# Expert rows turned on TensorE, three score banks, and a bias table in a graph attention layer with a routed expert layer

## The chip, the cores and the metric

One core of a Trainium2 chip runs the kernel. The metric is the device time of one execution in microseconds (us), as the median of several runs. A profiled execution has its own time and, inside it, a span from the first to the last instruction that the profiler records.

## What is computed

`x` is 4096 rows of 128, `adj` a 4096 x 4096 int32 matrix with about 0.2% ones. The layer is, cut to what matters:

```python
f = layernorm(x)
Qn, Kn = cos_normalize(f @ Wq.T), cos_normalize(f @ Wk.T)
att = softmax(where(adj > 0, Kn @ Qn.T, -9e15), axis=1)
prop = att @ f                      # a row without an edge keeps f
x = x + 0.5 * prop + 0.5 * f
g = layernorm(x)
logits = g @ Wg + bg + bias         # 8 experts, the best 2 of them, softmax over the 2
h = relu(einsum('td,edh->teh', g, W1) + b1)      # 256 hidden
y = einsum('teh,ehd->ted', h, W2) + b2
x = x + einsum('ted,te->td', y, combine)
```

## The kernel before

Every matrix product is made of fp16 and bf16 parts (a high half and a rest), three matmuls for one.

**Attention.** The 4096 rows are `C = 8` chunks of 512. A chunk takes `S = 16` steps `p`, each of 256 of the other rows; step `n = 16 c + p` runs from 0 to 127. `convert` (VectorE, L946) makes `noedge` from `adj_in` four steps ahead; SyncE loads `adj_in` in blocks of 2 MB, one for four steps (`load_adj`), and may load block `k` once `conv` says that block `k - 2` is converted. `scores(n)` (TensorE, L673 to L678) writes `ps_s[:, n % 2]`, two of 2 KB banks per step; `exps(n)` (ScalarE) makes `e_f` (Exp, L562) and `e_h` (L564) and `low(n)` (VectorE, L1018) the rest `e_l`; `attend(n)` (L734 to L738) adds to `ps_o`. In TensorE's order step `n` holds `scores(n + 2)`, then `attend(n)`. `exps(n + 1)` waits for `pv >= n`, since `e_f`, `e_h`, `e_l` have two buffers each; `low(n + 1)` stands in VectorE's step `n` behind whatever else that step has. At a chunk's end VectorE's `finish` reads `ps_o`, and TensorE waits for it ahead of `clear` (L845), which opens the next chunk.

**Routing.** Chunks 0 to 6 go through the experts by rows sorted to experts, in groups (0,1), (2,3), (4,5), (6). In the chunk after, VectorE and the others make residual, norm, gate and ranks at fixed `p`: transposes at 4, gate at 6, `weigh` at 9, `count` at 10, `route` (L1158 to L1190) at 11. `route` makes `idx` (where each row goes), `owner` (the expert of each tile of 128 rows) and `gw` (weights). GpSimd's `scatter(g)` (L483) sends the rows, 256 numbers each (high and low half), to `xs_rows` in DRAM, two indirect DMAs for each 128 rows. `xs_rows` are cleared first, by four DMAs that SyncE issues behind the first two blocks of `adj`.

**Tiles.** The groups have 23, 23, 23 and 15 tiles, 84 in all, of which 64 lie in the main loop (one for each step from step 53 with gaps, two for each in chunk 7) and 20 in the tail, steps 128 to 147. Four tiles are a piece. `load_rows` (SyncE) brings a piece into `xs` by a transposing DMA. `hidden` (TensorE, L756 to L758) loads the tile's expert from `owner` and makes the first layer in `ps_z`, in the tail in one of two banks of `ps_s`; ScalarE's `hidden` loads the same number and applies bias and Relu (L574), VectorE splits the result (L1025, L1027), `project` (TensorE, L769 to L776) makes the second layer in `ps_y` one step later; `evict` and `store_y` carry pieces to `ys_rows`. `gather` (GpSimd, L498) fetches `ys_rows` in the rows' own order into `yg`, two buffers, and `mix(v)` (VectorE, L1043) adds them: eight of the 14 in chunks 5 and 7, six in the dense stage.

**Dense stage.** Chunk 7 goes through all eight experts densely at the end: `dense_hidden(e)` (TensorE, L786 to L788), Relu and copy (ScalarE, L647, L652), `dense_low` (VectorE, L1213), `dense_project` (TensorE), `dense_mix` (VectorE, L1219), and `mix(8 + e - 1)` for `e` from 1 to 6. `store_out` writes the chunks.

## Time and profile before

| | us |
|---|---|
| median of 3 runs | 649.96 (649.25 to 651.3) |
| the profiled execution | 650.57 |
| its span | 648.6 |
| TensorE busy | 569.1 (88%) |
| VectorE busy | 490.3 (76%) |
| ScalarE busy | 385.2 (59%) |
| GpSimd busy | 199.5 (31%) |
| mean granted TensorE clock | 0.94 of full |

Busy time is time in which an engine has an instruction running; matmuls overlap, so their rows' lengths are more than the distance from one to the next, and a rate is read from the distances of starts. Times in rows are from the span's start. Engines in rows: PE is TensorE, DVE VectorE, ACT ScalarE, POOL GpSimd, SPq SyncE's queue.

### The profile page before, as it was taken

To read this page: it belongs to the slowest core of one execution; us is meant where nothing else is said; L and a number is where in the kernel's file an instruction comes from. 1 tells how busy PE (TensorE), PEld (TensorE's weight loads), DVE (VectorE), ACT (ScalarE), POOL (GpSimd) and SP (SyncE) were. 2 spreads that over 40 slices of the span, in tenths; PEclk is the share of its full clock that TensorE was granted. 3 is DMA by queue.
4 is the path that set the end of the run, shared out by engine and by line. 5 is a ranking of instruction groups with operands and counts; after the bars stand their busy time and mean duration, and the time that the engine had idled before them with its cause. 6 is when DMAs were issued, how large, how long until landed. Compare 5 with 4: busy or idle time off the path is not lost.

```text
span 648.6 us, 17704 instructions
## 1 busy us (share of the span) xinstructions
PE 569.1 (88%) x6566; PEld 432.4 (67%) x6663; DVE 490.3 (76%) x1133; ACT 385.2 (59%) x533; POOL 199.5 (31%) x186
## 2 busy tenths in 40 slices
PE   2466869999999899999999999999999988787972
PEld 2344557777777677777777777777777767565542
DVE  6989647787678867868788778887888786655574
...
GB/s 255 273 1 2 258 341 133 144 196 183 132 138 203 100 262 176 151 164 148 163 160 180 197 209 145 185 156 185 109 255 217 95 71 62 64 72 69 94 58 74
DMA packets 75459, 98.58 MB, mean 152 GB/s; under 512 B 25688, under 2 KB 56688, under 8 KB 75376
## 3 DMA queue, kind: packets, MB, share of 16 engines
...
## 4 chain that ended last, share of the span: by engine, by line
PE 59%; DVE 16%; issue 7%; ACT 6%; DVEq 5%; DMA 3%; POOL 2%; ACTq 0%; POOLq 0%
PE ps_o L734 7%; PE ps_s L678 7%; PE ps_o L738 7%; PE ps_o L736 7%; PE ps_s L673 6%; PE ps_s L676 6%; DVE e_l L1018 4%; PE ps_s L677 4%; PE ps_y L774 2%; POOL xt_yg L498 2%; DMA adj_in<-in_adj_dram 2%; ACT e_f L562 2%; ACT e_h L564 2%; PE ps_y L769 2%; PE ps_z L756 1%
## 5 line engine op out<-in xcount | busy, mean ns | idle before, releaser
L1018 DVE TENSOR_TENSOR e_l<-e_f,e_h 128x1024 bf16<-128x1024 f32 x128 | 158.5, 1239 | 72.7 <-ACT e_h L564 72.5
L562 ACT ACTIVATE e_f<-ps_s 128x1024 f32<-128x1024 f32 x128 | 131.0, 1023 | 117.8 <-PE ps_o L738 75.7
L734 PE MATMUL ps_o<-xa,e_h 128*128 128x129 f16 x1024 | 183.1, 223 | 7.4 <-DVE e_l L1018 7.3
L738 PE MATMUL ps_o<-xa,e_l 128*128 128x129 f16 x1024 | 183.1, 222 | 0.0
L736 PE MATMUL ps_o<-xl,e_h 128*128 128x128 bf16 x1024 | 182.8, 221 | 0.0
L564 ACT ACTIVATE e_h<-e_f 128x1024 f16<-128x1024 f32 x128 | 135.3, 1057 | 4.1
L734 PEld LDWEIGHTS ps_o<-xa,e_h 128*128 128x128 f16 x1024 | 100.8, 98 | 17.4 <-DVE e_l L1018 9.5
L736 PEld LDWEIGHTS ps_o<-xl,e_h 128*128 128x128 f16 x1024 | 101.4, 99 | 5.4
L673 PE MATMUL ps_s<-mask_i,noedge 128*128 128x128 bf16 x1024 | 99.7, 220 | 2.4 <-ACT kqh L544 2.4
L678 PE MATMUL ps_s<-kqh,kql 128*128 128x512 f16 x256 | 97.4, 380 | 4.9
L738 PEld LDWEIGHTS ps_o<-xa,e_l 128*128 128x128 bf16 x1024 | 100.9, 99 | 0.0
L946 DVE TENSOR_SCALAR noedge<-adj_in 128x1024 bf16<-128x1024 int32 x128 | 92.8, 726 | 9.5 <-DMA adj_in<-in_adj_dram 7.1
L676 PE MATMUL ps_s<-kqh 128*128 128x512 f16 x256 | 97.7, 382 | 0.0
L673 PEld LDWEIGHTS ps_s<-mask_i,noedge 128*128 128x128 bf16 x1024 | 73.6, 98 | 33.4 <-ACT kqh L544 2.6
L483 POOL DMA_INDIRECT xs_rows<-w_in,idx x56 | 65.8, 1175 | 97.0 <-issue 97.0
L498 POOL DMA_INDIRECT xt_yg<-ys_rows,idx x56 | 60.8, 1085 | 71.3 <-DVEq L1046 46.5
L459 POOL TENSOR_TENSOR rstd<-veps,half 128x4 f32<-128x4 f32 x8 | 10.2, 1280 | 214.8 <-DVE veps L1083 214.8
L574 ACT ACTIVATE w_in<-ps_z,b1c 128x128 f32<-128x128 f32 x128 | 40.0, 363 | 51.2 <-PE ps_z L758 50.9
L677 PE MATMUL ps_s<-kql,kqh 128*128 128x512 bf16 x163 | 62.3, 382 | 0.0
L678 PEld LDWEIGHTS ps_s<-kqh,kql 128*128 128x128 bf16 x256 | 25.1, 98 | 30.5 <-issue 0.6
L1025 DVE CAST w_in<-w_in 128x256 f16<-128x256 f32 x84 | 25.5, 304 | 23.8 <-ACT w_in L574 19.5
L1027 DVE TENSOR_TENSOR w_in<-w_in 128x256 bf16<-128x256 f32 x84 | 37.5, 446 | 6.3
...
## 6 DMA issues: line engine op xcount, KB each, us to landing
...
xs_rows<-w_in,idx POOLq DMA_INDIRECT x56
```

The source lines that it names most:

```text
L498: nc.gpsimd.indirect_dma_start(out=yg[:, v % 2, i, k, :], out_offset=None, in_=ys_d[g], in_offset=bass.IndirectOffsetOnAxis(ap=idx[:, k, t ...
L562: A.activation(e_f[:, u], ps_s[:, u], ACT.Exp, scale=SC).then_inc(e_ok, 1)
L564: A.activation(e_h[:, u], e_f[:, u], ACT.Copy).then_inc(eh_ok, 1)
L673: M.matmul(o[:, s * P:(s + 1) * P], noedge[:, bass.ds(n & (RING - 1), 1), s, b * P:(b + 1) * P].rearrange("p a j -> p (a j)"), mask_i[:], ...
L676: M.matmul(o, kqh[:, 1, j], kqh[:, 0, ch], start=False, stop=False, skip_group_check=True)
L677: M.matmul(o, kqh[:, 1, j], kql[:, 0, ch], start=False, stop=False, skip_group_check=True)
L678: mm = M.matmul(o, kql[:, 1, j], kqh[:, 0, ch], start=False, stop=True, skip_group_check=True)
L734: M.matmul(ps_o[:, s, 0:D + 1], e_h[:, u, w], tile(xa, j), start=False, stop=False, skip_group_check=True)
L736: M.matmul(ps_o[:, s, 0:D], e_h[:, u, w], tile(xl, j), start=False, stop=False, skip_group_check=True)
L738: mm = M.matmul(ps_o[:, s, 0:D + 1], e_l[:, u, w], tile(xa, j), start=False, stop=True, skip_group_check=True)
L946: V.tensor_scalar(noedge[:, bass.ds(n & (RING - 1), 1)].rearrange("p a s j -> p (a s) j"), adj_in[:, b, :, q * SW:(q + 1) * SW], 0, None, ...
L1018: V.tensor_tensor(e_l[:, u], e_f[:, u], e_h[:, u], ALU.subtract).then_inc(el_ok, 1)
```

## The change

- `load_rows` is a plain DMA into two buffers; TensorE's `turn_rows` makes two transposes for each tile into the bank `ps_t`, one step ahead (two in the tail), and ScalarE's `turned_rows` copies them to `xs_t`.
- The scores have three banks in a ring, of one half step each; Exp is done by halves, a step earlier; `e_h` and `e_l` have three buffers, and `low(n + 2)` stands at the end of VectorE's step `n`.
- In chunk 7 the two tiles of a step stand side by side in `ps_z`. In the tail the first layer rotates over three banks and `project` is two steps behind.
- `route` is cut into four parts in four steps. VectorE makes `owner_f` on all partitions and from it `bias_t`, each tile's bias, so that ScalarE loads no `owner`. TensorE loads `owner` one tile ahead in the tail.
- The clearing DMAs are 22, one in each step from 0.
- The gathers of groups 2 and 3 go to `yg_tail`, in `adj_in`'s storage, with no wait for `mixed`; their mixes are at `e` 0 to 5. The dense stage's first layer starts behind the last `project`.

```diff
+    LAG = 2
+    ER = 3
+    RP = 2
+    V_TAIL, V_ALL = FIRST_NT[2] // UNIT, sum(NT) // UNIT
...
+    def turned_at(n):
+        return [m for m in range(M_T) if STEP_OF[m] - (1 if STEP_OF[m] <= C * S else 2) == n]
+    TURN_OF = {m: n for n in range(STEPS) for m in turned_at(n)}
+    def projected(n):
+        return [m for m in range(M_T) if STEP_OF[m] + (1 if STEP_OF[m] < C * S - 1 else LAG) == n]
+    def evicted_at(n):
+        return [PIECE_OF[m] for m in projected(n + 1) if m + 1 == M_T or PIECE_OF[m + 1] != PIECE_OF[m]]
...
-        e_h = sb("e_h", [P, 2, PAIR * CH], F16)
-        e_l = sb("e_l", [P, 2, PAIR * CH], BF16)
+        e_h = sb("e_h", [P, ER, PAIR * CH], F16)
+        e_l = sb("e_l", [P, ER, PAIR * CH], BF16)
...
+        bias_t = sb("bias_t", [P, FB, M_T], F32)
...
-        xs = sb("xs", [P, PT, 2, PT * P], BF16)
+        xs = sb("xs", [P, RP, PT, 2 * D], F16)
...
+        ps_t = ps("ps_t", [P, CH], F32)
...
         unit_t_last = [unit_t[0], ps_z[:].bitcast(BF16)]
         y_of = [ps_o[:, 0:2, :].rearrange("p s (h d) -> p (s h) d", d=D), ps_y[:]]
-        z_tail = [ps_s[:, 1, 0:CH], ps_s[:, 1, CH:2 * CH]]
...
+        z_tail = [ps_s[:, b, :] for b in range(3)]
...
+        def z_of(m):
+            n = STEP_OF[m]
+            if n >= C * S:
+                return z_tail[n % 3]
+            i = tiles(n).index(m)
+            return ps_z[:, i * FB * P:(i + 1) * FB * P]
...
+        def yg_of(v):
+            return yg[:, v % 2] if v < V_TAIL else yg_tail[:, v - V_TAIL]
...
-                if j >= PT:
-                    sp.wait_ge(z_ps, PIECE_OF.index(j - PT + 1))
-                sp.dma_start_transpose(out=xs[:, j % PT, :, 0:n * P],
-                                       in_=xs_d[g][k * P:(k + n) * P, :]).then_inc(xs_in[j % PT], 16)
+                if j >= RP:
+                    sp.wait_ge(turned, PIECE_OF.index(j - RP + 1))
+                sp.dma_start(xs[:, j % RP, 0:n, :],
+                             xs_d[g][k * P:(k + n) * P, :].rearrange("(t p) d -> p t d", p=P)).then_inc(xs_in[j % RP], 16)
...
+            def clear_rows(i):
+                g, k, n = PIECE_AT[i]
+                sp.dma_start(xs_d[g][k * P:(k + n) * P, :].rearrange("(t p) d -> p t d", p=P),
+                             xs[:, 0, 0:1, :].broadcast_to([P, n, 2 * D])).then_inc(cleared, 16)
...
+                    sp.wait_ge(k2_set, 4)
+                if 0 <= n < N_P:
+                    clear_rows(n)
...
-                pool.wait_ge(idx_ok, g + 1)
-                pool.wait_ge(cleared, 16 * len(GROUPS))
+                pool.wait_ge(rows_ok, g + 1)
+                pool.wait_ge(cleared, 16 * N_P)
...
+                if g == 2:
+                    pool.wait_ge(conv, C * S)
...
-                    if v >= 2:
+                    if 2 <= v < V_TAIL:
...
+                if n >= 2:
+                    act.wait_ge(el_ok, n - 1)
+                if n >= ER:
+                    act.wait_ge(pv, n - ER + 1)
+                for b in range(PAIR):
+                    v = PAIR * n + b
+                    act.wait_ge(s_ps, v + 1)
+                    A.activation(e_f[:, n % 2, b * CH:(b + 1) * CH], ps_s[:, v % 3, :], ACT.Exp, scale=SC).then_inc(e_ok, 1)
+                act.wait_ge(e_ok, PAIR * (n + 1))
+                A.activation(e_h[:, u], e_f[:, n % 2], ACT.Copy).then_inc(eh_ok, 1)
+            def turned_rows(m):
+                act.wait_ge(turned, turned_at(TURN_OF[m])[-1] + 1)
+                if m >= PT:
+                    act.wait_ge(z_ps, m - PT + 1)
+                A.activation(xs_t[:, m % PT], xt_ps2[:, m % PT], ACT.Copy).then_inc(turned_ok, 1)
...
-                e = act.value_load(owner[0:1, m:m + 1], min_val=0, max_val=E_N - 1)
-                act.wait_ge(z_ps, m + 1)
+                act.wait_ge(z_ps, tiles(STEP_OF[m])[-1] + 1)
                 if m >= 2:
...
                     mm = A.activation(h_f[:, m % 2, f * P:(f + 1) * P], z[:, f * P:(f + 1) * P], ACT.Relu,
-                                      scale=1.0 / W_SCALE, bias=b1c[:, bass.ds(e * FB + f, 1)])
+                                      scale=1.0 / W_SCALE, bias=bias_t[:, f, m:m + 1])
...
-                        act.wait_ge(el_ok, n)
-                        act.wait_ge(pv, n)
-                    exps(n + 1, 1 - u)
+                if n < C * S - 2:
+                    exps(n + 2, (n + 2) % ER)
...
                 for m in tiles(n):
                     if m in FIRST_TILE:
-                        act.wait_ge(idx_ok, FIRST_TILE.index(m) + 1)
-                    hidden(m, z_tail[n % 2])
+                        act.wait_ge(bias_ok, FIRST_TILE.index(m) + 1)
+                    hidden(m, z_of(m))
+                for m in turned_at(n):
+                    turned_rows(m)
...
-                    o = ps_s[:, u, b * CH:(b + 1) * CH]
+                    v = PAIR * n + b
+                    if v >= 3:
+                        pe.wait_ge(e_ok, v - 2)
+                    o = ps_s[:, v % 3, :]
...
-            def hidden(m, z):
+            def turn_rows(m):
                 j, k = PIECE_OF[m], m - PIECE_OF.index(PIECE_OF[m])
+                if k == 0:
+                    pe.wait_ge(xs_in[j % RP], 16 * (j // RP + 1))
+                pe.wait_ge(turned_ok, turned_at(TURN_OF[m])[0])
+                for h in range(2):
+                    mm = M.transpose(xt_ps2[:, m % PT, h], xs[:, j % RP, k, h * D:(h + 1) * D], ident_h[:])
+                mm.then_inc(turned, 1)
...
-                e = pe.value_load(owner[0:1, m:m + 1], min_val=0, max_val=E_N - 1)
-                if k == 0:
-                    pe.wait_ge(xs_in[j % PT], 16 * (j // PT + 1))
-                hi = xs_h[:, j % PT, 0, k * P:(k + 1) * P]
-                lo = xs_l[:, j % PT, 1, k * P:(k + 1) * P]
+                owners[m] = pe.value_load(owner[0:1, m:m + 1], min_val=0, max_val=E_N - 1)
+            def hidden(m, z):
+                e = owners[m]
+                pe.wait_ge(turned_ok, m + 1)
+                hi, lo = xs_t[:, m % PT, 0], xs_t[:, m % PT, 1]
...
-                for m in tiles(n)[:1]:
-                    pe.wait_ge(h_ok, m)
-                    owners[m] = hidden(m, ps_z)
+                for m in tiles(n):
+                    load_owner(m)
+                for i, m in enumerate(tiles(n)):
+                    pe.wait_ge(h_ok, m - i)
+                    hidden(m, z_of(m))
...
-                attend(n, p, u)
-                for m in tiles(n - 1):
+                attend(n, p, n % ER)
+                for m in projected(n):
                     project(m, owners[m])
-                for m in tiles(n)[1:]:
-                    pe.wait_ge(h_ok, m)
-                    owners[m] = hidden(m, ps_z)
...
                 for m in tiles(n):
-                    pe.wait_ge(h_ok, m - 1)
-                    owners[m] = hidden(m, z_tail[n % 2])
-                for m in tiles(n - 1):
+                    if n == C * S:
+                        load_owner(m)
+                    pe.wait_ge(h_ok, m - 2)
+                    hidden(m, z_of(m))
+                for m in tiles(n + 1):
+                    load_owner(m)
+                for m in projected(n):
                     project(m, owners[m])
+                for m in turned_at(n):
+                    turn_rows(m)
...
+            for n in range(STEPS, STEPS + LAG):
+                for m in projected(n):
+                    project(m, owners[m])
+            pe.wait_ge(h_ok, M_T)
             dense_hidden(0)
-            for m in tiles(STEPS - 1):
-                project(m, owners[m])
-            pe.wait_ge(h_ok, M_T)
...
+            def low(n):
+                u = n % ER
                 dve.wait_ge(eh_ok, n + 1)
-                V.tensor_tensor(e_l[:, u], e_f[:, u], e_h[:, u], ALU.subtract).then_inc(el_ok, 1)
+                if n >= ER:
+                    dve.wait_ge(pv, n - ER + 1)
+                V.tensor_tensor(e_l[:, u], e_f[:, n % 2], e_h[:, u], ALU.subtract).then_inc(el_ok, 1)
...
-                V.tensor_tensor(upto[:], offs[:], used[:], ALU.add)
-                dve.drain()
-                V.tensor_tensor(past[:, 0:n_t, :], by_1[:, 0:n_t].unsqueeze(2).broadcast_to([1, n_t, E_N]),
-                                upto[0:1, :].unsqueeze(1).broadcast_to([1, n_t, E_N]), ALU.is_ge)
+                dve.drain()
+            def route_slots(g):
+                nt = NT[g]
...
+                dve.drain().then_inc(rows_ok, 1)
+            def route_tiles(g):
+                nt, n_t = NT[g], TILES[g]
+                V.tensor_tensor(upto[:], offs[:], used[:], ALU.add)
...
-                V.tensor_scalar(owner[:, FIRST_TILE[g]:FIRST_TILE[g] + n_t], owner_f[:, 0:n_t], float(E_N - 1), None,
-                                ALU.min)
+                V.tensor_scalar(owner_f[:, 0:n_t], owner_f[:, 0:n_t], float(E_N - 1), None, ALU.min)
+                dve.drain()
+                V.tensor_copy(owner[:, FIRST_TILE[g]:FIRST_TILE[g] + n_t], owner_f[0:1, 0:n_t])
                 dve.drain().then_inc(idx_ok, 1)
...
+                for f in range(FB):
+                    V.tensor_tensor(of_f[:, f, 0:n_t, :], past[:, 0:n_t, :],
+                                    b1c[:].rearrange("p (e f) -> p f e", f=FB)[:, f, :].unsqueeze(1).broadcast_to(
+                                        [P, n_t, E_N]), ALU.mult)
+                dve.drain()
+                V.tensor_reduce(bias_t[:, :, FIRST_TILE[g]:FIRST_TILE[g] + n_t], of_f[:, :, 0:n_t, :], AX_X, ALU.add)
+                dve.drain().then_inc(bias_ok, 1)
...
-                if n < C * S - 1:
-                    if n > 0:
-                        dve.wait_ge(pv, n)
-                    low(n + 1, 1 - u)
...
+                if c > 0 and p == ROUTE + 1 and ends_group(c - 1):
+                    route_slots(group_of(c - 1))
+                if c > 0 and p == ROUTE + 2 and ends_group(c - 1):
+                    route_tiles(group_of(c - 1))
+                if c > 0 and p == ROUTE + 3 and ends_group(c - 1):
+                    route_weights(group_of(c - 1))
                 if c in (5, 7) and p in (8, 10, 12, 14):
                     mix((c - 5) // 2 * 4 + (p - 8) // 2)
...
+                if n < C * S - 2:
+                    low(n + 2)
+                for m in tiles(n):
+                    hidden(m)
...
-                if 1 <= e < 7:
-                    mix(8 + e - 1)
+                if e < V_ALL - V_TAIL:
+                    mix(V_TAIL + e)
```

TensorE, one step of the tail in the kernel before (the first layer of a tile is L756 to L758, the second L769 to L776, `value_load` the TENSOR_LOAD; `w_in` is the storage of `w1_in`, in which the hidden layer lies):

```order
L756 ISA
L756 MATMUL ps_s<-xs,w1h 128x128
L757 MATMUL ps_s<-xs,w1h 128x128
L758 REGISTER_ALU
L758 MATMUL ps_s<-xs,w1l 128x128
L769 ISA
L769 MATMUL ps_y<-b_p,ones 128x128
...
L776 MATMUL ps_y<-w2h,w_in 128x128
L748 TENSOR_LOAD owner
L748 ISA x2
L756 ISA
L756 MATMUL ps_s<-xs,w1h 128x128
```

and in the changed kernel, where the second layer at this place is that of the tile two steps back, and `ps_t<-ident_h,xs` is the pair of transposes of a later tile:

```order
L825 REGISTER_ALU
L825 MATMUL ps_s<-w_in,w1l 128x128
L813 TENSOR_LOAD owner
L813 ISA x2
L835 ISA
L835 MATMUL ps_y<-b_p,ones 128x128
...
L842 MATMUL ps_y<-w2h,w_in 128x128
L806 MATMUL ps_t<-ident_h,xs 128x128 x2
L823 ISA
L823 MATMUL ps_s<-w_in,w1h 128x128
```

The owner's load now stands ahead of the second layer, for the next tile, and two matmuls of 128 columns have come in behind it.

ScalarE, one main-loop step with a tile, before (L562, L564 are `exps`, L574 the tile's two Relu):

```order
L562 ACTIVATE e_f<-ps_s 128x1024
L564 ACTIVATE e_h<-e_f 128x1024
L569 TENSOR_LOAD owner
L569 ISA x2
L574 ISA
L574 ACTIVATE w_in<-ps_z,b1c 128x128
L574 ISA
L574 ACTIVATE w_in<-ps_z,b1c 128x128
```

and in the changed kernel:

```order
L613 ACTIVATE e_f<-ps_s 128x512 x2
L615 ACTIVATE e_h<-e_f 128x1024
L631 ACTIVATE w_in<-ps_z,bias_t 128x128 x2
L622 ACTIVATE w_in<-ps_t 128x256
```

The exponential is in two halves, the load of the owner and its register work are gone, and one copy of 256 columns out of `ps_t` has come in at the end of the step.

VectorE, the routing of group 0 in the changed kernel (L1237 to L1246 are `route_rows`, L1255 to L1260 `route_slots`, L1266 and on `route_tiles`; before, the same work, L1158 to L1190, stands in one piece between two `e_l` rows):

```order
L1246 SCALAR_TENSOR_TENSOR dst_f<-offs,ps_z 128x64
L1019 TENSOR_SCALAR noedge<-adj_in 128x1024
L1094 TENSOR_TENSOR e_l<-e_f,e_h 128x1024
L1019 TENSOR_SCALAR noedge<-adj_in 128x1024
L1255 SCALAR_TENSOR_TENSOR tmp_r<-rk,dst_f 128x64
...
L1260 CAST idx<-slot_f 128x2x8
L1094 TENSOR_TENSOR e_l<-e_f,e_h 128x1024
L1019 TENSOR_SCALAR noedge<-adj_in 128x1024
L1266 TENSOR_TENSOR upto<-offs,used 128x8
```

Each of four consecutive steps now holds one part of the routing, and the indices (`idx`) are written in the second of them.


## Rows read from the trace of the kernel before

**Rows 1.** Windows: stretch, us; busy us per engine (instructions); granted clock; DMA share; GB/s.

```profile
303.00:361.00 58.00, 57.17 (x733) 45.28 (x744) 48.09 (x113) 38.70 (x56) 17.32 (x15) 1.00 0.52 161
568.00:578.00 10.00, 8.01 (x60) 5.30 (x58) 6.03 (x21) 2.50 (x8) 1.04 (x1) 0.50 0.31 74
```

**Rows 2.** The chain of waits in time: the `clear` that opens chunks 0, 1, 2, 7.

```profile
74.15 0.53 PE ps_o L845 x2
...
131.55 0.60 PE ps_o L845 x2
...
183.33 0.60 PE ps_o L845 x2
...
486.96 0.53 PE ps_o L845 x2
```

**Rows 3.** Timeline, TensorE: two bare steps open (L673); `project` opens in two tile steps.

```profile
82.19 0.39 PE L673 MATMUL ps_s<-mask_i,noedge 128*128 128x128 bf16 x4
...
85.30 0.39 PE L673 MATMUL ps_s<-mask_i,noedge 128*128 128x128 bf16 x4
...
304.05 0.22 PE L769 MATMUL ps_y<-b_p,ones 3*128 x1
...
308.08 0.22 PE L769 MATMUL ps_y<-b_p,ones 3*128 x1
```

**Rows 4.** Timeline, VectorE, step 4 of chunk 0.

```profile
93.69 0.69 DVE L946 TENSOR_SCALAR noedge<-adj_in 128x1024 bf16<-128x1024 int32 x1 [7.13 <-DMA adj_in<-in_adj_dram]
```

**Rows 5.** Timeline, TensorE: `attend` of step 44 opens; `attend` of 122, 123, 127 ends.

```profile
224.59 0.23 PE L734 MATMUL ps_o<-xa,e_h 128*128 128x129 f16 x1 [1.74 <-DVE e_l L1018]
...
524.10 0.22 PE L738 MATMUL ps_o<-xa,e_l 128*128 128x129 f16 x1
...
529.75 0.22 PE L738 MATMUL ps_o<-xa,e_l 128*128 128x129 f16 x1
...
557.98 0.22 PE L738 MATMUL ps_o<-xa,e_l 128*128 128x129 f16 x1
```

**Rows 6.** Timeline, TensorE: the first two of 16 transposes of 128 columns.

```profile
71.35 0.22 PE L701 MATMUL ps_y<-ident_h,e_h 128*128 128x128 f16 x1
71.41 0.22 PE L702 MATMUL ps_z<-ident_b,e_l 128*128 128x128 bf16 x1
```

**Rows 7.** Timelines, GpSimd and TensorE: first and last of 16 scatters of group 0; tile 0.

```profile
222.35 1.20 POOL L483 DMA_INDIRECT xs_rows<-w_in,idx  x1 [23.93 <-issue]
...
245.60 1.54 POOL L483 DMA_INDIRECT xs_rows<-w_in,idx  x1 [0.30 <-issue]
...
254.30 0.23 PE L756 MATMUL ps_z<-xs,w1h 128*128 128x128 f16 x1
```

**Rows 8.** Groups of instructions on ScalarE: shapes, count, busy us, mean ns, idle before.

```profile
L564 ACT ACTIVATE e_h<-e_f 128x1024 f16<-128x1024 f32 x128 | 135.3, 1057 | 4.1
L562 ACT ACTIVATE e_f<-ps_s 128x1024 f32<-128x1024 f32 x128 | 131.0, 1023 | 117.8 <-PE ps_o L738 75.7 <-DVE e_l L1018 29.1 <-issue 12.9
L574 ACT ACTIVATE w_in<-ps_z,b1c 128x128 f32<-128x128 f32 x128 | 40.0, 363 | 51.2 <-PE ps_z L758 50.9
L647 ACT ACTIVATE e_f<-ps_s,b1c 128x512 f32<-128x512 f32 x16 | 10.8, 677 | 6.3 <-PE ps_s L788 6.3
```

**Rows 9.** Timeline, TensorE: `project` opens for tiles 64 and 83 of 84.

```profile
565.35 0.28 PE L769 MATMUL ps_y<-b_p,ones 3*128 x1
...
607.44 0.23 PE L769 MATMUL ps_y<-b_p,ones 3*128 x1
```

**Rows 10.** Timeline, VectorE, dense stage: `dense_mix(0)`, two `dense_low`, the last `mix`.

```profile
612.40 1.12 DVE L1219 SCALAR_TENSOR_TENSOR base<-ps_o,cw,base 128x128 f32<-128x128 f32 x4
...
617.80 1.29 DVE L1213 TENSOR_TENSOR e_l<-e_f,e_h 128x512 bf16<-128x512 f32 x2 [0.17 <-issue]
...
621.81 1.29 DVE L1213 TENSOR_TENSOR e_l<-e_f,e_h 128x512 bf16<-128x512 f32 x2 [0.26 <-issue]
...
641.11 1.44 DVE L1043 SCALAR_TENSOR_TENSOR base<-xt_yg,gw,base 128x128 f32<-128x128 f32 x4 [1.73 <-DMA xt_yg<-ys_rows,idx]
```

133 lines of the change are left out of this document (67 added, 66 removed).

## The prediction

> **What bounds the kernel now.** I read the windows first, then the chain of waits, then timelines where the chain changes. In the middle TensorE is busy 57.2 of 58.0 us at the full clock, VectorE 48.1 and ScalarE 38.7; in the tail it is busy 8.0 of 10 us at half clock, and no engine is full [rows 1]. The chain meets one `clear` per chunk: chunk 0 takes 57.4 us, chunk 1, which has no tiles, 51.8 us [rows 2]. A bare step is 3.11 us from `scores` to `scores`; with a tile it is 4.03 [rows 3], so a tile costs 0.92. TensorE runs such steps without a gap, so only TensorE's own work and the few stops of the main loop can move it. Three stretches follow different rules: main loop (TensorE's rate), tail (latency from engine to engine), dense stage (VectorE and the gathers).
>
> The sum is made against the profiled execution, 650.6 us with a span of 648.6; the median shown is 0.6 lower.
>
> **Main loop, what goes.**
> - Chunk 0: VectorE waits 7.13 us for a block of `adj` [rows 4], which was issued behind four clearing DMAs. Now each clearing is 1/22 of the bytes and that block is ahead of all of them. Chunk 1 less its transposes and gate (0.8) is 51.0; 57.4 - 51.0 = 6.4 saved. Bound below: if clearing and `adj` still meet, 3.
> - Group 0's `route` holds `low`, and TensorE's `attend` waits 1.74 us [rows 5]. With `low` two steps ahead and `route` in four parts this goes: 1.7.
> - Chunk 7 has the same, dearer, as VectorE does two tiles per step. From its `clear` at 486.96 [rows 2] to the end of `attend(127)` at 557.98 [rows 5] are 71.0 us. Its work at the bare rate: 15 steps x 3.11 = 46.7, plus `clear` and one `attend` 1.8, less the two `scores` that steps 126 and 127 no longer have (1.75 each) 3.5, plus transposes, gate and count 1.1, plus 16 tiles' worth x 0.92 = 14.7: 60.8. So 10.2 us are stops; one is plain, 5.65 us between the ends of `attend` 122 and 123 [rows 5], a stretch with half the expert work of a full one. Third bank, third buffer and the split routing take away the order that makes them; I take 9, since VectorE keeps its load. Bound below 3 (only the one plain stop).
>
> What is late next is TensorE's own work. `low(n + 2)` ends about 4.8 us after step `n` opens (`scores` 1.75, two halves of Exp, `e_h` 1.06, then 1.2), and is wanted 8 us after; even VectorE's routing parts of 1.5 us fit.
>
> **Main loop, what comes.**
> - Two transposes for each of 64 tiles. Transposes of 128 columns start 0.06 us apart [rows 6]: 64 x 2 x 0.056 = 7.2 us, all on the path.
> - The scatter of group 0 starts later, since `idx` is in `route_slots`, one step behind `route_rows`, and VectorE's step itself now begins some 1.4 us later against TensorE's: 3.3 us together. The 16 scatters go from 222.35 to 247.1 [rows 7], the load takes about 3, and TensorE now needs the rows at the end of step 52, 2.0 us ahead of the 254.30 at which tile 0 starts [rows 7] (`scores` lies between), and gets there 1.9 sooner as the stop of step 44 is gone. 222.35 + 3.3 + 24.8 + 1.2 (landing) + 3 = 254.7 against about 250: 4.7 us of a stop, once. Bounds 0 and 7. The other groups have over 35 us for it.
> - ScalarE gets two halves of Exp in place of one, and a copy. By its rows [rows 8]: 2 x 0.68 + 1.06 + 2 x 0.36 + 0.47 (256 columns, between 0.363 at 128 and 0.677 at 512) = 3.6 us, against a tile step of 4.03 + 0.11 = 4.15. It is hidden, with half a microsecond to spare.
> - The bias table, some 2 us of VectorE for each group, and the 22 small clearings cost nothing while VectorE has the 10 us of 58 idle that the windows show [rows 1]; were that gone, 4 x 2 = 8 us. The removed `owner` loads of ScalarE ran ahead of its waits: nothing.
> - Plain loads in place of transposing ones: SyncE issues them up to five steps ahead; no gain, no loss.
>
> Net: -6.4 - 1.7 - 9 + 7.2 + 4.7 = -5.2.
>
> A price speaks against this change. The rows have transposes 0.056 us apart in a stream, each hidden behind the next. The Trainium skill, "VectorE: DVE Perf Modes", section "The three transpose paths", gives 390 ns for a 128x128 on TensorE. By that, if each pair were to wait for itself, 64 x 0.78 = 50 us would stand where 7.2 stands, and the kernel would be slower, about 675. The pair is followed by `scores`, which needs nothing of it, so I go by the row.
>
> **Tail.** From the end of `attend(127)` at 557.98 to the last `project`, which opens at 607.44 and takes 0.6, are 50.0 us; the cadence is (607.44 - 565.35) / 19 = 2.2 us per tile [rows 9], as `project` of a tile waits for ScalarE and VectorE right after it. Two steps of lag and three banks loosen that. Then the longest engine counts. TensorE at half clock: 15 matmuls x 0.107 + 0.15 of address work = 1.75. ScalarE: 0.73 + 0.47 = 1.2. VectorE: 6.03 us in 10 [rows 1] at 2.2 us each is 1.33. I take 1.75: 22 steps (20 and the lag) x 1.75 = 38.5, plus 1.2 at the start, 39.7: -10.3. Bounds of the cadence 1.4 (VectorE alone, TensorE at full clock) and 2.2 (nothing gained).
>
> **Dense stage.** Its first layer used to start ahead of the last `project`, 607.44 + 0.6 to `dense_mix(0)` at 612.40 [rows 10] being 4.4 us; now the whole chain of some 7 us follows: +2.6. From `dense_mix(0)` to the last `dense_mix` (641.11 + 1.44 + 1.4) were 31.5 us. One expert with a mix takes VectorE 4.01 us (617.80 to 621.81), and later ones more, as their `mix` waits for gathers [rows 10]. Now the gathers of group 2 lie under the tail (16 x 1.3 = 21 us of 40) and those of group 3 need 10 us from the tail's end, ahead of their mixes. So: 2.8 (no `dense_low`) + 5 x 4.0 + 2.5 + 1.2 = 26.5: -5.0. Net -2.4; bounds -5 and 0.
>
> **Sum:** 650.6 - 5.2 - 10.3 - 2.4 = 632.7, less 0.6: **632**.
>
> **Rivals.**
> - *Fast tail.* With the waits gone TensorE could stay at the full clock, at which it enters the tail; then 1.4 us per tile, 7.7 less: 624. For it: the middle, busy all the time, is at 1.00 [rows 1]. Against: at 1.4 us its work is 1.04, three quarters. By the Trainium skill, "TensorE: Matmul & The Clock Gate", section "Part 1: The HAM clock gate", half rate is the default and activity lifts it; the trace agrees at both ends, and the case between is open.
> - *Slow tail.* Eviction of `ps_y` between pieces, VectorE's norm and gate of chunk 7 and the transposes' own round trip keep 2.2 us: +9.9, 642.
> - *VectorE is the cause in chunk 7.* Then its stops stay but for the plain one: 3 in place of 9, +6: 638.
> - *ScalarE becomes the bound, slower than before.* Its copy at a step's end waits for TensorE's transposes, and the next Exp is behind it. If waits between its five instructions bring its step from 3.6 to 4.8 or so, TensorE waits 0.65 in 46 single-tile steps and 9 double ones: 55 x 0.65 = 36, 668. The point is 0.33 us per step (18 / 55), that is ScalarE at 4.5. For it: all its work with tiles is in one order. Against: the rows leave 0.5 us, and Exp now starts with a half.
>
> **How the numbers follow.** Forecast 55%, fast tail 17%, slow tail 14%, VectorE in chunk 7 8%, ScalarE 6%. What a measurement here can tell from no change is about 0.3%, 2 us. From 618 (fast tail with no stop at group 0: 624 - 4.7, less 1) to 644 (slow tail with bounds) more than 8 in 10 lie. All but the last case are faster; of its 6%, 4 are slower and 2 may end level, so faster 0.94, same 0.02, slower 0.04.
>
> **What would show it.** Right: chunk 0 near 51 us from `clear` to `clear`; tile steps of 4.15; one stop of TensorE of some us ahead of the transposes of tile 0; chunk 7 near 64; `project` to `project` in the tail 1.75 at half clock; dense experts 4.0 apart on VectorE, with no DMA wait ahead of `mix`. Wrong: tile steps over 4.3, with `scores` waiting for Exp (ScalarE); repeated waits of the transposes for `xs`; a tail at 2.2.

## The result: 0.45% faster, and the profile after

The changed kernel takes 647.98 us (median of 10 runs, 644.85 to 649.07), the kernel before 650.54 on the same chip (10 runs, 649.25 to 651.42): ratio 0.9955, 95% interval 0.994 to 0.9971. The forecast of 632 (618 to 644) was wrong. The profiled execution took 648.08 us, with a span of 646.3 us against 648.6.

First the `clear` of each chunk and the end of `attend(127)`, from the timeline of TensorE in the changed kernel; they answer to [rows 2] and the last of [rows 5].

```profile
74.42 0.38 PE L911 MATMUL ps_o<-zero 1*128 1x512 f16 x1
...
124.80 0.60 PE L911 MATMUL ps_o<-zero 1*128 1x512 f16 x2
...
175.93 0.60 PE L911 MATMUL ps_o<-zero 1*128 1x512 f16 x2
...
228.68 0.60 PE L911 MATMUL ps_o<-zero 1*128 1x512 f16 x2 [1.24 <-DVE base L1140]
...
296.46 0.60 PE L911 MATMUL ps_o<-zero 1*128 1x512 f16 x2
...
364.11 0.60 PE L911 MATMUL ps_o<-zero 1*128 1x512 f16 x2
...
427.03 0.60 PE L911 MATMUL ps_o<-zero 1*128 1x512 f16 x2
...
494.56 0.60 PE L911 MATMUL ps_o<-zero 1*128 1x512 f16 x2
...
565.11 0.22 PE L795 MATMUL ps_o<-xa,e_l 128*128 128x129 f16 x1
```

The differences, and the same for some kernels of the experiments (chunk 7 runs to the start of the last matmul of `attend(127)`, 0.2 us ahead of its end, in both kernels as in the prediction; the tail from there to the last `project`, whose 0.6 us are in it; then the rest of the span):

| us | chunk 0 | 1 | 2 | 3 | 4 | 5 | 6 | 7 | tail | rest |
|---|---|---|---|---|---|---|---|---|---|---|
| before | 57.5 | 51.8 | 54.2 | 60.2 | 63.9 | 61.1 | 64.2 | 71.1 | 50.1 | 40.6 |
| changed | 50.4 | 51.1 | 52.7 | 67.8 | 67.6 | 62.9 | 67.5 | 70.6 | 44.2 | 37.0 |
| e1_early | 50.4 | 51.1 | 52.7 | 66.4 | 66.1 | 61.6 | 66.2 | 67.8 | 43.9 | 37.0 |
| e2_early_slots | 50.4 | 51.1 | 52.6 | 62.7 | 65.6 | 61.6 | 65.4 | 67.4 | 45.1 | 37.9 |
| e15_best5 | 50.4 | 51.1 | 51.5 | 62.9 | 65.1 | 61.6 | 65.5 | 66.0 | 43.0 | 36.9 |

So the early chunks gave 9.3 us, the chunks 3 to 6 took back 16.4, chunk 7 gave 0.5, the tail 5.9 and the dense stage 3.6: together 2.9 us less, of which the spans show 2.3, since the part ahead of the first `clear` took 0.3 more and the rest is rounding. That part wanders from 71.7 to 74.7 us between the profiles of all kernels here, so stages are compared, not ends.

The windows that answer to [rows 1], 58 us of the middle and 10 of the tail: TensorE is no longer full in the middle (56.2 of 58, before 57.2).

```profile
313.60:371.60 58.00, 56.17 (x712) 42.88 (x711) 46.39 (x114) 40.11 (x71) 18.91 (x18) 1.00 0.50 175
570.00:580.00 10.00, 8.08 (x82) 6.23 (x82) 7.59 (x28) 4.42 (x14) 1.20 (x1) 0.83 0.39 106
```

**Where TensorE now stands in the main loop.** Timeline, VectorE, steps 4 and 5 of chunk 4, with TensorE's next `hidden` behind it:

```profile
315.41 1.23 DVE L1094 TENSOR_TENSOR e_l<-e_f,e_h 128x1024 bf16<-128x1024 f32 x1
316.55 0.68 DVE L1178 TENSOR_TENSOR kql<-ps_z,kqh 128x512 bf16<-128x512 f32 x1
```

```profile
318.15 0.23 PE L823 MATMUL ps_z<-w_in,w1h 128*128 128x128 f16 x1 [0.24 <-issue]
```

`transposed` (L1178) reads `ps_z`, which TensorE's transposes filled at 313.49; it stands at the start of VectorE's step 5, and so behind `low(n + 2)` of step 4 (L1094). TensorE's `hidden` of step 5 needs the same bank, waits, and only then loads its expert number. (ScalarE's copy of the same bank, which `transposed` needs too, was over at 315.86; in all of the chunks 3 to 7 it ended some 0.8 us or more ahead of `low`, and VectorE went from `low` to `transposed` without a gap.) Step 5 costs 0.56 us more than its instructions in this chunk. A bare interval between the ends of two `attend` is 3.1 us, a tile 1.05 with its transposes; what is over that sum in an interval I call excess. At steps 5, 7 and 11, where `hidden` follows a reading of `ps_z`, the excess of chunks 3 to 7 is 12.1 us together (6.0, 1.2 and 4.9). Not all of that is new: at step 123 (step 11 of chunk 7) the kernel before stood at the same hand-over. There the last reading of `ps_z` by `route` (VectorE) and TensorE's `hidden` behind it were, by the timelines of the kernel before:

```profile
533.96 0.19 DVE L1167 SCALAR_TENSOR_TENSOR dst_f<-offs,ps_z 128x32 f32<-128x32 f32 x1
```

```profile
535.33 0.29 PE L756 MATMUL ps_z<-xs,w1h 128*128 128x128 f16 x1 [2.42 <-issue]
```

The trace names "issue"; by the code TensorE waits there for that reading and then loads its expert number. The interval took 8.7 us before, where its instructions come to 5.0, and 7.7 in the changed kernel, where they come to 5.2.

**Step 52.** The stops of TensorE in the changed kernel from 230 to 260 us (the view of waits: us in total, times, longest), and VectorE and GpSimd at the place (timelines):

```profile
PE ps_z L894 <- DVEq L1172: 3.8, 1, 3.8
PE ps_z L823 <- issue: 0.7, 1, 0.7
```

```profile
244.30 1.12 DVE L1170 TENSOR_SCALAR xc<-base,mv,rstd 128x128 f32<-128x128 f32 x4 [5.12 <-POOL rstd L502]
```

```profile
217.67 1.59 POOL L526 DMA_INDIRECT xs_rows<-w_in,idx  x1 [27.42 <-issue]
...
242.23 0.96 POOL L526 DMA_INDIRECT xs_rows<-w_in,idx  x1 [0.30 <-issue]
243.21 1.05 POOL L502 TENSOR_TENSOR rstd<-veps,half 128x4 f32<-128x4 f32 x1
```

Read upward from TensorE: the transposes of chunk 2 (L894) wait for `normalise` (L1170), this for GpSimd's root (L502), and this stands in GpSimd's queue behind the last of 16 scatters. The excess of the interval is 4.8 us.

**The tail.** Timeline, TensorE: four `project` in a row. (The sequencer is the part of an engine that does its waits and its register work; the profile shows these as rows of their own, such as PEldq.)

```profile
576.69 0.22 PE L835 MATMUL ps_y<-b_p,ones 3*128 x1 [0.75 <-DVE w_in L1111]
...
578.87 0.22 PE L835 MATMUL ps_y<-b_p,ones 3*128 x1 [0.90 <-issue]
...
580.76 0.22 PE L835 MATMUL ps_y<-b_p,ones 3*128 x1 [0.54 <-issue]
...
582.73 0.28 PE L835 MATMUL ps_y<-b_p,ones 3*128 x1
```

Nearly 2.0 us from one to the next, at full clock (to 580.9) and at half clock alike. "issue" means that no engine held it. What stood there are sequencer rows of L813, the owner load, whose durations all 84 share (ns, min/median/max; first and last start):

```profile
L813 PEldq TENSOR_LOAD <-owner x84: 295/301/612, 250.6 to 603.8; - x84
L813 PEldq FUSED_REGOPS  x84: 151/151/165, 251.2 to 604.1; - x84
L813 PEldq SEQ_ASSERT  x84: 18/18/24, 251.5 to 604.3; - x84
```

In the tail step ahead of 580.76 the last `hidden` matmul starts at 580.00, the load at 580.01, its check is over at 580.59, and `project` follows. Nothing is queued on TensorE meanwhile.

**The dense stage** (timeline, VectorE, `dense_mix` of experts 0, 1, 2 and 7; [rows 10] before): no DMA wait is left.

```profile
616.89 1.12 DVE L1325 SCALAR_TENSOR_TENSOR base<-ps_o,cw,base 128x128 f32<-128x128 f32 x4
...
620.87 1.12 DVE L1325 SCALAR_TENSOR_TENSOR base<-ps_y,cw,base 128x128 f32<-128x128 f32 x4
...
624.89 1.12 DVE L1325 SCALAR_TENSOR_TENSOR base<-ps_o,cw,base 128x128 f32<-128x128 f32 x4
...
642.36 1.12 DVE L1325 SCALAR_TENSOR_TENSOR base<-ps_y,cw,base 128x128 f32<-128x128 f32 x4
```

### The profile page after: what moved, and what is told of

It reads as the page before. It is cut to its first block, busy times and chain, and to the rows that moved or that the text cites. A ratio compares the mean times of both kernels' runs of the same rounds, so it can differ in the third digit from the quotient of the medians.

```text
span 646.3 us, 18169 instructions
## 1 busy us (share of the span) xinstructions
PE 579.1 (90%) x6831; PEld 438.6 (68%) x6831; DVE 498.6 (77%) x1153; ACT 430.9 (67%) x745; POOL 206.5 (32%) x186
## 4 chain that ended last, share of the span: by engine, by line
PE 67%; issue 10%; DVE 9%; DVEq 5%; ACT 4%; POOL 4%; DMA 1%; ACTq 0%
PE ps_o L791 8%; PE ps_o L795 7%; PE ps_s L730 7%; PE ps_o L793 7%; PE ps_s L733 7%; PE ps_s L734 7%; PE ps_s L735 7%; POOL xs_rows L526 3%; PE ps_y L840 3%; PE ps_y L835 2%; PE ps_z L823 2%; PE ps_y L841 1%; PE ps_y L842 1%; PE ps_t L806 1%; DVE base L1325 1%
## 5 line engine op out<-in xcount | busy, mean ns | idle before, releaser
L613 ACT ACTIVATE e_f<-ps_s 128x512 f32<-128x512 f32 x256 | 152.5, 597 | 106.1 <-PE ps_s L735 104.5
L1094 DVE TENSOR_TENSOR e_l<-e_f,e_h 128x1024 bf16<-128x1024 f32 x128 | 159.5, 1246 | 76.6 <-ACT e_h L615 73.0
L526 POOL DMA_INDIRECT xs_rows<-w_in,idx x56 | 68.2, 1217 | 117.8 <-issue 117.8
L734 PE MATMUL ps_s<-kql,kqh 128*128 128x512 bf16 x256 | 97.8, 382 | 0.0
L1019 DVE TENSOR_SCALAR noedge<-adj_in 128x1024 bf16<-128x1024 int32 x128 | 95.3, 745 | 1.3
L502 POOL TENSOR_TENSOR rstd<-veps,half 128x4 f32<-128x4 f32 x8 | 13.5, 1692 | 202.3 <-DVE veps L1162 202.2
L622 ACT ACTIVATE w_in<-ps_t 128x256 f16<-128x256 f16 x84 | 31.1, 383 | 39.9 <-PE ps_t L806 39.5
L543 POOL DMA_INDIRECT xt_yg<-ys_rows,idx x32 | 38.6, 1205 | 26.7 <-DVEq L1125 18.4
L631 ACT ACTIVATE w_in<-ps_z,bias_t 128x128 f32<-128x128 f32 x128 | 38.2, 358 | 5.1 <-PE ps_z L825 5.1
L1103 DVE TENSOR_TENSOR w_in<-w_in 128x256 bf16<-128x256 f32 x84 | 35.8, 426 | 6.6 <-issue 0.4
```

The source lines that it names most:

```text
L526: nc.gpsimd.indirect_dma_start(out=xs_d[g], out_offset=bass.IndirectOffsetOnAxis(ap=idx[:, k, t:t + 1], axis=0), in_=x2r[:, i // SUB, i % ...
L613: A.activation(e_f[:, n % 2, b * CH:(b + 1) * CH], ps_s[:, v % 3, :], ACT.Exp, scale=SC).then_inc(e_ok, 1)
L734: M.matmul(o, kqh[:, 1, j], kql[:, 0, ch], start=False, stop=False, skip_group_check=True)
L1019: V.tensor_scalar(noedge[:, bass.ds(n & (RING - 1), 1)].rearrange("p a s j -> p (a s) j"), adj_in[:, b, :, q * SW:(q + 1) * SW], 0, None, ...
L1094: V.tensor_tensor(e_l[:, u], e_f[:, n % 2], e_h[:, u], ALU.subtract).then_inc(el_ok, 1)
```

## The experiments

Ratios are to the kernel before, run on the same chip (650.1 to 650.9 us); the changed kernel's own is 0.9955.

**The hand-over of `ps_z`.** e1_early moves VectorE's three readings, and ScalarE's copy from behind `exps(n + 2)` to between its Exp halves and its `e_h`:

```diff
-                if c > 0 and p == LOW_X:
-                    transposed(c - 1)
-                if c > 0 and p == RANK:
-                    read_gate(c - 1)
-                if c > 0 and p == ROUTE and ends_group(c - 1):
-                    route_rows(group_of(c - 1))
...
+                if c > 0 and p == TURN_X:
+                    transposed(c - 1)
+                if c > 0 and p == GATE:
+                    read_gate(c - 1)
+                if c > 0 and p == COUNT and ends_group(c - 1):
+                    route_rows(group_of(c - 1))
                 if n < C * S - 2:
                     low(n + 2)
```

> The changed kernel with only the hand-over of ps_z moved: VectorE's three readings of ps_z (residual halves, gate, counts) and ScalarE's copy of it stand in the step of the TensorE block that they read, ahead of low(n + 2), where the changed kernel puts them at the start of the next step, behind low(n + 2). Theory A (the new stops at steps 5, 7 and 11 of the chunks 3 to 7, 6.0 + 1.2 + 4.9 = 12.1 us together in the changed kernel's trace, come from low(n + 2) standing ahead of the reading): most of them go, the last attend ends near 555 us in place of 565.1, and the time is 636 to 640 us. Rival B (TensorE's own added work fills these steps, the reading is not what it waits for): within 2 us of the changed kernel's 648, and the intervals stay as they are.

639.06 us, 0.9821 (0.9793 to 0.985). The last matmul of the last `attend` opens at 556.6. The excess of steps 5, 7 and 11 went from 12.1 to 1.6 us (0.78 twice in chunk 7), while the stops at steps 52, 79, 111 and 127 grew by 2.4 together. Theory A holds; this order alone cost 1.3% of the time. The run moves ScalarE's copy too, which bears on step 5 only; that VectorE's order is what held step 5 in the changed kernel is read from the rows above, and no run moves one without the other.

e2_early_slots adds this, in the same step 10:

```diff
+                if c > 0 and p == COUNT and ends_group(c - 1):
+                    route_slots(group_of(c - 1))
                 for m in tiles(n):
                     hidden(m)
```

> As the run above, and route_slots follows low(n + 2) in the same step, one step (3.1 to 4.1 us) ahead of where it was, so that the scatters start earlier. Theory A (the 4.8 us that TensorE stands at step 52 for the first rows of group 0 are the scatter's late start): that stop shrinks to 0 to 1.5 us, and the time is 3 to 4.5 us below the run above. Rival B (the scatters' own length or the row transfer sets it, or POOL is busy at that time): within 1 us of the run above.

634.24 us, 0.9751 (0.9726 to 0.9777): 4.8 less by the medians, 3.0 by the spans. The excess at step 52 went from 5.4 to 0.2, and 1.45 appeared at step 53. A holds as to the scatter's start.

**What waits for the scatters.** e13_pool_split, on the changed kernel:

```diff
                 for i in range(NT[g]):
+                    if g == 0 and i == 6:
+                        second_rstd(2)
                     for k in range(2):
```

> The changed kernel with only this: on GpSimd, the reciprocal root of chunk 2's second normalisation (second_rstd(2)) stands between the 12th and the 13th of group 0's 16 scatters, not behind the last. Theory A (at step 52 TensorE does not stand for the rows of tile 0, as the prediction had it, but for the transposes of chunk 2, whose normalise on VectorE waits 5.12 us for that root, which is queued behind the scatters): the 4.8 us at step 52 fall to 0 to 1.5, VectorE's wait ahead of normalise to under 1 us, and the time falls by 3 to 4.8 us, to 643 to 645; the 1.76 at step 53 may stay or grow by up to 1. Rival B (the prediction's own: the rows of tile 0 land too late): the stop stays at 4.8 or moves to the turning of the rows, and the time stays within 1.5 us of 648.

647.43 us, 0.9961 (0.9946 to 0.9976): no change. The root's wait is gone, and this is TensorE's view of waits in its place (230 to 260 us):

```profile
PE ps_t L809 <- DMA xs<-xs_rows: 4.3, 1, 4.3
PE ps_s L738 <- issue: 0.2, 1, 0.2
```

By time Rival B holds. The stop moved by one interval, from the transposes of chunk 2 to the turning of tile 0, and kept its size (4.8 + 1.8 before, 6.6 now). So both were right at once: the last scatter starts at 242.2 in the changed kernel, and behind it run two chains of nearly one length, the root with `normalise`, and the transfer of tile 0's rows. The trace named only the one that TensorE meets first. Taking one of the two away gains nothing; an earlier start of the scatters helps both, as e2 showed.

**The tail.** e3_tail_owners:

```diff
+                if n == C * S:
+                    for m in range(N_MAIN, M_T):
+                        load_owner(m)
                 for m in tiles(n):
-                    if n == C * S:
-                        load_owner(m)
                     pe.wait_ge(h_ok, m - 2)
                     hidden(m, z_of(m))
-                for m in tiles(n + 1):
-                    load_owner(m)
```

> The changed kernel with only this: TensorE's sequencer loads the expert numbers of the 20 tail tiles in one go ahead of the tail, not one per tail step between hidden and project. Theory A (in the tail the sequencer's load, its register operations and its check stand between the last hidden matmul and the first of project, 0.6 us of empty TensorE a step, since nothing is queued there; that is why a tail step is 2.0 us and not 1.75): the tail step falls to 1.3 to 1.6 us and the time by 6 to 12 us, to 636 to 642; the loads themselves cost 0.4 to 0.6 us each once, less if they lie beside the matmuls queued. Rival B (ScalarE's copy and pair of Relu, about 1.25 us with their gaps, and the half granted clock set the step; the idle time only changes its place): tail step 1.8 or more, time within 3 us of 648.

652.01 us, 1.0034 (1.001 to 1.0058): slower than the changed kernel. The step did fall, here in the timeline of TensorE:

```profile
589.66 0.22 PE L835 MATMUL ps_y<-b_p,ones 3*128 x1 [0.89 <-DVE w_in L1110]
...
591.03 0.22 PE L835 MATMUL ps_y<-b_p,ones 3*128 x1
...
592.56 0.22 PE L835 MATMUL ps_y<-b_p,ones 3*128 x1
...
593.68 0.22 PE L835 MATMUL ps_y<-b_p,ones 3*128 x1
...
595.99 0.22 PE L835 MATMUL ps_y<-b_p,ones 3*128 x1 [0.99 <-DVE w_in L1110]
```

1.1 to 1.5 us, and 2.3 where a piece ends and `ps_y` has to be evicted: 1.7 on average in place of 2.0. But the 20 loads ahead of the tail left TensorE empty, by its view of waits (565 to 612 us), 0.6 us for each:

```profile
PE ps_s L823 <- issue: 12.2, 1, 12.2
```

The mechanism of A was right, its price for the loads ("beside the matmuls queued") wrong, and the time with it.

e4_both joins the last two.

> The second and the third run's edits together. If both theories A hold and the stretches are independent, the gains add: 648 - 13.5 - 9 = about 625.5 us (622 to 630). Rival: the sum falls short by more than 3 us because an earlier end of the main loop leaves a transfer (the last rows of group 3, or the gathers) as the bound of the tail.

639.2 us, 0.9816 (0.9784 to 0.9849): 5 us above e2, as the loads again cost more than the shorter steps give (TensorE is empty for 12.2 us ahead of the tail). No transfer bounds the tail, so the rival's reason is not the one either.

e12_lag1 sets `LAG = 1`.

> The changed kernel with LAG = 1, project one step behind hidden in the tail as in the kernel before. Theory A (a tail step is a ring on TensorE: hidden 0.5, load and its register work 0.7, project 0.6, turning 0.12; with LAG 1 project also waits for the Relu pair and VectorE's halves of the same round, 1.4 to 1.6 us after hidden, of which the load hides 0.7): tail step 2.6 to 2.9 us, time 10 to 17 us above 648. Rival B (the sequencer's work covers that chain too, and the lag is worth little): tail step 2.0 to 2.2, time within 4 us of 648.

650.29 us, 1.0002 (0.9985 to 1.0019). The tail's step is 2.0 us all the same, but for one of 3.3; its tail is 2.3 us longer. Rival B holds: without the lag nearly all steps keep their length, and the lag gave those 2.3 us. I take it that the sequencer's work covers most of the chain over ScalarE and VectorE; no run shows that by itself.

**Transposes.** e7_turn_twice turns each tile's rows twice (`for h in (0, 1, 0, 1)`).

> The changed kernel with TensorE turning each tile's rows twice over (four transposes of 128 x 128 a tile in place of two; the second pair writes the same values). Theory A (a pair costs TensorE the 0.11 us by which the starts are apart in its trace, and nothing else waits for it): 64 x 0.113 = 7.2 us more in the main loop and 20 x 0.12 = 2.4 in the tail, so 656 to 659 us. Rival B (a transpose costs what the Trainium skill's page on the VectorE's performance modes gives for a TensorE transpose of this size, 390 ns): 84 x 0.78 = 65 us more, 710 us. Rival C (hidden, the 7.2 us of my sum are no cost): within 2 us of 648.

651.7 us, 1.0013 (0.9988 to 1.0038): 3.7 us more by the medians, 5.3 by the spans. In the steps that nothing else holds the excess is 0.11 us a tile, as A has it, and an interval with four transposes shows in the timeline as

```profile
324.32 0.39 PE L806 MATMUL ps_t<-ident_h,xs 128*128 128x128 f16 x4
```

four within 0.39 us. At the stops the extra pair vanished into the wait, and the tail did not grow (44.3 against 44.2), since there the sequencer sets the step and not TensorE's work. The chunks 3 to 7 grew by 6.3 us together, of which about 1.4 lie at steps 123 and 124 at the half granted clock (548.5 to 551.9), which the changed kernel's profile has not. So A's price was right, and its 9.6 us and its range (656 to 659) were not; C is out by the medians, if not by much, and B is far off.

**The clearing.** e8_clears_ahead puts the four whole DMAs back into the changed kernel.

> The changed kernel with only the clearing as before: four DMAs of whole groups on SP's queue, ahead of the loop, in place of 13 pieces from step 0 on. Theory A (in chunk 0 the third block of adj lands late behind these DMAs; that stop of 6.6 us is what the pieces take away): chunk 0 is 56 to 58 us in place of 50.3, and the time 653 to 656. Rival B (the third score bank and the scores two steps ahead ride over the late block, so the pieces are worth little): chunk 0 below 53 us, the time within 2.5 us of 648.

650.08 us, 0.9997 (0.9975 to 1.0019). VectorE still waits for the block of `adj`:

```profile
91.88 0.69 DVE L1019 TENSOR_SCALAR noedge<-adj_in 128x1024 bf16<-128x1024 int32 x1 [3.82 <-DMA adj_in<-in_adj_dram]
```

but chunk 0 is 51.2 us, 0.8 more than with the pieces; chunk 7's 1.6 us more in that profile lie at a half granted clock from 545.9 to 549.3. Theory A fell. (The expectations of this run and the next say 13 pieces; the code has 22, as the change says.) e9_before_pieces gives the pieces to the kernel before.

> The kernel before with only the clearing changed: the 13 pieces from step 0 on, in place of four DMAs ahead of the loop. The run that put the clearing back into the changed kernel showed chunk 0 at 51.2 us, not at 57. Theory A (the late third block of adj is real, and either cure takes it away: the pieces by making it early, the scores two steps ahead by riding over it): chunk 0 of the kernel before falls from 57.4 to 50.4 to 51.5, the time to 643.5 to 645.5. Rival B (the stop had another cause, such as two banks alone, and the pieces do nothing): within 1.5 us of 650.5.

643.18 us, 0.9884 (0.9863 to 0.9906), chunk 0 at 50.7. So the late block is real, and either cure takes away nearly all of it: the pieces, or the rest of the change. Which part of the rest does it is not separated. It is not `scores` two steps ahead, as both kernels have that; what is new are the third bank, the earlier Exp and `low`, and the third buffers. By itself the clearing in pieces beats the whole change.

**The bias table.** e6_act_loads takes away the part of `route_tiles` behind `idx_ok` and:

```diff
+                e = act.value_load(owner[0:1, m:m + 1], min_val=0, max_val=E_N - 1)
                 act.wait_ge(z_ps, tiles(STEP_OF[m])[-1] + 1)
...
-                                      scale=1.0 / W_SCALE, bias=bias_t[:, f, m:m + 1])
+                                      scale=1.0 / W_SCALE, bias=b1c[:, bass.ds(e * FB + f, 1)])
```

> The changed kernel with only the bias table undone: ScalarE loads each tile's expert number again and takes the bias column by it; VectorE makes no table. Theory A (ScalarE's load is hidden in the steps with one tile and in the tail, whose steps of 2.0 us TensorE's sequencer sets; only chunk 7, with two tiles a step, could show it; and VectorE's table costs two stops of 0.6 to 0.7 us at steps 79 and 111): 645 to 652 us, no more than 0.6% from 648. Rival B (the table is what the change gains by, since ScalarE's load sits between its wait and the Relu): 655 us or more, chunk 7 longer by over 5 us.

646.65 us, 0.995 (0.9926 to 0.9975): the table is worth nothing that can be told. It moves time: without it chunk 2 is 1.2 us shorter (the 1.24 ahead of the `clear` at 228.68 is `finish` held up by VectorE's tables) and the excess at steps 79 and 111 is gone. Chunk 7 is 1.2 us longer, but all of that lies at step 123, where this profile has the half granted clock (539.4 to 542.9) and the changed kernel's has not, so it isn't laid to ScalarE.

**Toward a better kernel.** Five kernels build on e2. e5_best had 13 early owner loads, eight of them at steps 124 to 127, VectorE's tile table early, and in the last steps `turn_rows` ahead of `project`.

> The kernel of the early hand-over and early slots, with two edits more. (1) The expert numbers of 13 of the 20 tail tiles are loaded one or two a step under the matmuls of chunk 7 (steps 0 to 4 and 12 to 15 of it), not in the tail; VectorE makes group 3's tile table one step after its slots for that. (2) At steps 125 to 127 TensorE turns the next rows ahead of project, not behind it. Theory A (a load costs TensorE 0.5 to 0.6 us only where nothing is queued behind it, as 20 in one go cost 10.4 us; with them away a tail step is near 1.6 us; ScalarE's copy of the turned rows is what steps 126 and 127 wait for, 1.25 us each): 634.2 - 13 x 0.4 - 2.5 = 626.5 us, 624 to 630. Rival B (the loads delay the queue of chunk 7 by their full 0.5 us each, as in the run with all 20 in one go): 632 or more, with chunk 7 longer by 5 us or more.

635.5 us, 0.9783 (0.9748 to 0.9818): chunk 7 grew by 4.8 us, all of it at steps 124 to 127 (from 547.1 to 550.5 at the half granted clock), so Rival B holds there, in part; the five loads at steps 0 to 4 cost nothing. The tail is 40.4 us, 4.7 less than in e2, so the eight loads cost in chunk 7 what all 13 saved in the tail. (The profiled execution took 631.7 us, the median is 635.5.) e10_best2 keeps only those five.

> The kernel of the early hand-over and early slots, with the rows turned ahead of project at steps 125 to 127, and the expert numbers of only the first five tail tiles loaded in chunk 7, at its steps 0 to 4. Theory A (with the loads at steps 124 to 127 gone, which cost 5 us of chunk 7 in the run with 13 early loads, chunk 7 keeps its 65.5 us less 1 to 2.5 for the turned rows, and the first tail steps are 1.2 us): 629 to 632 us. Rival B (turning ahead only moves the wait): chunk 7 at 65 us or more, 632 to 634.

631.88 us, 0.9709 (0.9681 to 0.9736). Chunk 7 is 67.3, 0.1 less than in e2: turning ahead only moved the wait (B), and the gain is the tail's (1.5 us) and the dense stage's (0.9). The time lies in A's range, but not by A's reason. e11_best3 spreads the tables over steps 11, 12 and 13.

> As the run above, and VectorE's routing spread: the tile table at step 11, the weights at step 12 (14 in chunk 7), the bias table at step 13. Theory A (the stops of 1.07 at step 48, 0.7 at 79 and 0.5 at 111 are the piled-up tables that delay finish and the eviction of ps_y): these three go, 1.5 to 2.3 us less than the run above. Rival B (they are finish's and the eviction's own length): within 0.5 us of it.

631.55 us, 0.9706 (0.9676 to 0.9735). The 1.07 at step 48 and 0.5 of the 0.67 at step 79 went; 1.3 came at step 52, since the steps before it are shorter and the scatters are not. By the spans and the medians the two are level. e14_best4 adds the split of e13 and this:

```diff
+                for m in tiles(n) + early_owner(n):
+                    load_owner(m)
                 if tiles(n):
                     if p == TURN_X + 1:
                         pe.wait_ge(t_l, c)
...
-                for m in tiles(n) + early_owner(n):
-                    load_owner(m)
```

> All edits that gained, together: early hand-over, early slots, spread routing tables, rows turned ahead of project at steps 125 to 127, five early owner loads, GpSimd's root between the scatters, and in the steps that wait for ps_z TensorE loads the owner ahead of that wait, not behind it. Theory A (at step 53 of the last version TensorE stands 1.07 us with an issue and not a wait named: the load behind the wait; at step 52 1.46 us for the root): these two take 2 to 4 us from its 631.5: 627.5 to 629.5. Rival B (VectorE's slow e_l and convert beside GpSimd's split of the rows, 1.67 us each in place of 1.23 and 0.69, are what step 53 waits for): 630 to 631.5.

634.74 us, 0.9773 (0.9754 to 0.9792), slower: chunk 3 is 68.2, with 4.23 us of waiting for the rows of tile 0, and neither theory had that. e15_best5 takes the split back.

> The last kernel with GpSimd's root back behind the 16th scatter: early hand-over, early slots, spread tables, rows turned ahead of project at the end, five early owner loads, and the owner load ahead of the wait for ps_z. Theory A (the split only laid bare the transfer of tile 0's rows, 4.2 us that stood behind the root, and let GpSimd's scatters end no earlier; the loads ahead of the wait took the 0.8 us each at steps 117 and 123): chunk 3 falls from 68.5 to 63 to 64.3 us, chunk 7 stays at 64.2, the time is 628.5 to 631. Rival B (the load ahead of the wait is what made chunk 3 long): chunk 3 stays at 66 or more, 633 to 635.

629.12 us, 0.9681 (0.9656 to 0.9705), the fastest here, 2.9% under the changed kernel's 647.98 and 3.2% under the kernel before. The loads ahead of the wait took the two stops of 0.8 in chunk 7, and 1.0 of the 1.45 at step 53: that much of it was the load, the rest may be VectorE's slow rows below. What is left of excess in the main loop of its profile is about 5.6 us: 1.5 at step 52, 0.5 at 53, 0.6 at 79, 109 and 111, and 3.0 at steps 125 to 127.

## Why the prediction was wrong

**The step that failed** is "What is late next is TensorE's own work ... even VectorE's routing parts of 1.5 us fit". I checked that `low(n + 2)` is in time for its `attend`, and not what stands behind `low` on VectorE. Moving `low` to the end of the step moved its three readings of `ps_z`, which open the next step, by that much against TensorE, and `hidden` waits for them. I had the shift in hand, as my term for the scatter says "VectorE's step itself now begins some 1.4 us later against TensorE's", and did not carry it to the readings. These hand-overs hold 12.1 us of excess in the changed kernel; e1 took away 10.5 of that and gained 8.9 us of time. The sum's -5.2 for the main loop with +12.1 is +6.9; measured +6.6. That the two come so close is in part chance, as smaller terms which neither has cancel (2.5 us at steps 126 and 127, 1.2 at the end of chunk 2, 0.7 more gained in chunk 0). Against the profiled 648.1 the sum of 632.7 falls short by 11.8 us in the main loop and 4.4 in the tail, while the dense stage gave 1.2 more than forecast.

**Term by term.**
- Chunk 0: -6.4, measured -7.1. The size held, the reason was half of it: the prediction laid the term to the clearing in pieces, and e8 and e9 show that the pieces alone or the rest of the change alone are enough.
- Step 44: -1.7, gone; but chunk 2 is only 1.5 shorter, since 1.2 came back at its end through the tables that I had at nothing.
- Chunk 7: -9 (bound 3), measured -0.5. The "one plain" stop was misread: counted by their matmuls, the rows at 524.10 and 529.75 [rows 5] are `attend` 121 and 122, and the long interval is the next one, 8.7 us to 538.42, where `hidden` stands behind `route`'s reading of `ps_z` and the owner load. The third bank and the split of `route` leave that wait in place. The stops of before were 10.2 by the prediction's sum; after, excess is 7.3, of it 4.9 the hand-overs and 2.5 at steps 126 and 127, and about 2 us of the transposes come on top. The "bound below 3" was none, as it took in no new stop.
- Transposes: +7.2. The spacing held in the trace and under doubling.
- Scatter of group 0: +4.7, measured 4.8 at step 52, with 1.7 more at step 53. The trace seemed to contradict the mechanism, and e13 showed that it stands right behind a second one of the same length that I had not seen: GpSimd's root in the same queue.
- ScalarE: hidden, as said; e7 and e6 show no wait for it in single-tile steps. At steps 126 and 127, with two tiles and no `scores`, the trace names its copy of the turned rows for 1.4 of the 2.5 us.
- Bias table: "cost nothing" was true within 1 to 2 us only.
- Tail: -10.3, measured -5.9. The mis-sized term is the cadence: 2.0 against 1.75, at either clock (but for the last two steps, which have only `project`: 0.97, where the kernel before took 2.0 and 3.2; 3.2 of the 5.9 us are there). I had 0.15 us "of address work"; the owner load is 0.6 us of sequencer time with nothing queued behind it. It was there before too, and neither the lag (e12) nor more work for TensorE (e7) moves the step, while taking the loads out does (e3: 1.7).
- Dense stage: -2.4, measured -3.6. From the last `project` to `dense_mix(0)` came +3.2 (forecast +2.6); from there to the last one's end are 26.6 us against 26.5 forecast. What is behind the last `dense_mix`, which the sum left out, went from 4.7 to 2.8 us.

**The rivals.** "Slow tail" (642) came nearest, by other reasons than it named. "Fast tail" fell: the clock goes up and down through the tail (the window at 570 has a mean of 0.83) and the step stays. By the Trainium skill's rule weighed there ("TensorE: Matmul & The Clock Gate", section "Part 1: The HAM clock gate") half rate is the default and activity lifts it; the trace shows both rates in this tail, and steps mostly of 1.9 to 2.1 us at both, so the gain did not hang on it. "ScalarE becomes the bound" named the wrong engine, but its point was right in kind: a few tenths in each of some steps eat the whole gain. The 50 us that the price of 390 ns for a 128x128 in the Trainium skill ("VectorE: DVE Perf Modes", section "The three transpose paths") would give, if each pair waited for itself, did not come; in this stream a pair costs 0.11 us.

Open: how the 1.25 us each at steps 126 and 127 could be had back (turning ahead did not do it), and what of the 0.46 left at step 53 is VectorE's.
